# A four-layer kernel on one core: a new order of projection and routing, resident inputs, two shared products moved behind the expert loop, and a different stream of token gathers

### Which function is being tuned?

```
x = x + tanh(g0) * retention(norm(x), ctx, ctx)   # A = max(|sum over batch of Q K^T * decay|, 1); O = A V; group norm; relu(x wg) * Y @ wo
x = x + tanh(g2) * moe(norm(x))                   # 32 experts, top 4 of 4 of 8 groups, capacity 128, plus a shared expert
x = x + tanh(g1) * cross_attention(norm(x), ctx)  # softmax over 64 context tokens, masked
x = x + tanh(g3) * bitnet_ffn(norm(x))            # ternary weights, 8-bit activations, 1024 wide
```

### Which lines change?

Loads: x is loaded by SP in 8 pieces at once, the transposed context by ACT in 8 pieces at once into `ctxT_all`, where it stays (the ring and the second load of it go); weights of the routing follow at once, the experts' weights when the context has landed. The context itself comes later: 12 of 16 tiles after the logits, 4 after the late products, since its space now holds the transposed normed tokens of all items (`xnT8`).

Order: projection and routing are one list on PE, ACT and DVE. V is no longer made with the scores but from step 8 on, beside the making of A and the first items of the routing. On DVE the items lie at lags 39 to 44 (six deep in place of four): `route_a` is cut after part 12, `route_b` in two places, `x1` in three.

Late products: the shared expert is computed in the routing for 6 items (`NSH`), its halves apart; for the last two it is computed after the expert loop, and added in the first steps of the last part. The attention mask moves from POOL (ahead of the gathers) to ACT (after the late products). The rows of token numbers (`te`) are made by ACT in place of DVE. The sums of the ternary weights move into the routing's tail.

Experts: one ACT instruction converts the whole list at once; the rows have four slots per expert of a pair in place of two.

```diff
@@ SP
-            with sp.Fori(0, (NP - 2) // 2) as j:
-                for k in range(2):
-                    i = Item(2 + k, j)
-                    hold(sp, (c_x[k], i.at(8, -8 * k)))
-                    sp.dma_start(x_all[:, tiles(i), :], xv[:, tiles(i), :]).then_inc(c_x[k], 16)
-            sp.wait_ge(v1, NP // 2)
+            load_x(Item(0))
+            sp.dma_start(ident[:, :], a["c_ident"]).then_inc(c_in, 16)
+            sp.dma_start(whT[:, :, :], a["whT"]).then_inc(c_in, 16)
+            load_x(Item(1))
...
+            for n in range(2, NP):
+                load_x(Item(n))
...
-            sp.wait_ge(v1, NP)
+            for n in range(NP):
+                sp.wait_ge(c_ct[n], 16)
             sp.dma_start(upT[:, :, :, :], a["upT"]).then_inc(c_w3, 16)
             sp.dma_start(dnT[:, :, :], a["dnT"]).then_inc(c_w3, 16)
-            sp.dma_start(ctx_all[:, :, :], cv).then_inc(c_ctx, 16)
-            sp.dma_start(ctxT_all[:, :, :], ctv).then_inc(c_ctx, 16)
...
+            for h in range(2):
+                sp.wait_ge(su2[h], NP)
+            sp.dma_start(ctx_all[:, 2 * NSH:NT, :], cv[:, 2 * NSH:NT, :]).then_inc(c_ctx2, 16)
             sp.wait_ge(yc3, NG)
             sp.dma_start(lnw, a["lnw"].to_broadcast([P, I])).then_inc(c_lnw, 16)
@@ POOL
-                (3, route_weights), (0, rstd_shift(sto, lambda i: i.at(4, 4), mv, ve, rs, sh, GN_EPS, rso)),
-                (1, rstd_shift(x2, lambda i: i.at(5, 5), mvx, vex, rsx, shx, LN_EPS, rs2))])
...
-            for b in range(2):
-                ins = pl.tensor_scalar(mnegb[:, :, b, :], msk8[:, :, :], -1.0, -NEG, ALU.add, ALU.mult)
...
+                (4, route_weights), (2, rstd_shift(x2, lambda i: i.at(5, 5), mvx, vex, rsx, shx, LN_EPS, rs2)),
+                (0, rstd_shift(sto, lambda i: i.at(4, 4), mv, ve, rs, sh, GN_EPS, rso))])
@@ gather_tokens
-                    hold(pl, (tixs[e], i.at(1, 1)), *slot_free(t3[e], i))
+                    q = i.c % 4
+                    hold(pl, (tixs, 1), (t3[e], i.c - 3))
@@ ACT
-            load_ring(Item(1), 1)
-            run_steps(act, NP, [(2, p1_v), (0, load_ring_next), (0, p1_t)])
...
-            run_steps(act, NP, [(0, z), (2, relu_shared), (0, affine), (2, square_shared), (1, xn_), (1, copy_xnT),
-                                (1, tanh_logits)])
+            run_steps(act, NP, [
+                (13, affine), (19, early(square_shared)), (14, xn_), (16, token_rows), (14, copy_xnT), (8, p1_v),
+                (14, tanh_logits), (18, early(relu_shared(1))), (0, p1_t), (12, z), (17, early(relu_shared(0))),
+                (17, weight_abs)])
...
             act.wait_ge(ia2, NP)
-            run_steps(act, NG, [(0, token_index(0)), (4, square_h), (2, copy_xeT), (0, token_index(1))])
+            act.activation(tix[:, :], idxf[:, :], ACT.Copy).then_inc(tixs, 1)
+            run_steps(act, NG, [(2, square_h), (0, copy_xeT)])
+
+            for n in range(NSH, NP):
+                for h in range(2):
+                    relu_shared(h)(Item(n), n % 2)
+                square_shared(Item(n), n % 2)
@@ PE
-            run_steps(pe, NP, [(0, p1_t), (1, p1_v), (1, p1_s), (0, p1_p)])
...
-            run_steps(pe, NP, [
-                (1, p2_w), (3, p2_sd), (2, p2_xt), (0, p2_o), (2, p2_lg), (3, p2_pos), (2, p2_su), (1, p2_y),
-                (3, p2_ix), (0, p2_zt)])
+            run_steps(pe, NP, [
+                (15, p2_lg), (20, early(p2_sd(0))), (13, p2_w), (17, p2_ix), (13, p2_zt), (12, p2_o), (0, p1_t),
+                (8, p1_v), (18, early(p2_su(1))), (16, p2_pos), (10, p1_at), (17, early(p2_su(0))), (1, p1_p),
+                (14, p2_xt), (19, early(p2_sd(1))), (2, p1_s), (13, p2_y)])
...
+            for n in range(NSH, NP):
+                for h in range(2):
+                    p2_su(h)(Item(n), n % 2)
+            for n in range(NSH, NP):
+                for tt in (1, 0):
+                    p2_sd(tt)(Item(n), n % 2)
@@ DVE
-            run_steps(dve, NP, [(0, p1_stats), (0, p1_norm), (1, p1_pt)])
...
-                (3, route_b(0)), (0, o_stats), (2, route_a(0)), (3, route_b(1)), (3, shared), (3, route_b(2)),
-                (2, route_a(1)), (3, route_b(3)), (2, route_a(2)), (2, route_a(3)), (2, route_a(4)),
-                (2, route_a(5)), (2, route_a(6)), (2, route_a(7)), (1, x1), (2, route_a(8)), (2, route_a(9)),
-                (2, route_a(10)), (3, add_slots), (2, route_a(11)), (2, route_a(12)), (2, route_a(13)),
-                (2, route_a(14)), (2, route_a(15)), (0, wy), (2, route_a(16))])
+                (44, route_b(2)), (43, route_a(13)), (44, route_b(3)), (43, route_a(14)), (44, route_b(4)),
+                (43, route_a(15)), (43, route_a(16)), (2, p1_norm), (41, x1(0)), (42, route_a(0)), (41, x1(1)),
+                (42, route_a(1)), (41, x1(2)), (44, add_slots), (29, a_blocks), (42, route_a(2)), (42, route_a(3)),
+                (42, route_a(4)), (42, route_a(5)), (47, early(shared)), (42, route_a(6)), (42, route_a(7)),
+                (42, route_a(8)), (42, route_a(9)), (42, route_a(10)), (42, route_a(11)), (42, route_a(12)),
+                (40, wy), (4, p1_pt), (26, a_matrix), (43, route_b(0)), (43, route_b(1)), (39, o_stats),
+                (0, p1_stats)])
@@ route_b, part 3
-                        c(dve.tensor_tensor(te[:, :, :], oh[:, :, :, :].rearrange("p t k e -> p t (k e)"),
-                                            tokid[:, tiles(i), None].to_broadcast([P, 2, TOPK * E]), ALU.mult))
@@ DVE, last part
-                (2, x3), (4, h_(1)), (4, hw_(1)), (0, combine(0)), (3, h_(0)), (6, final(1)), (1, smax), (4, hscale),
+                (0, late_shared), (2, x3), (4, h_(1)), (4, hw_(1)), (0, combine(0)), (3, h_(0)), (6, final(1)), (1, smax), (4, hscale),
```

More of the change, by code:

```diff
@@ L281, in build @@
         c_lnw = sem("ln_weight_in")
-        tixs = [sem(f"token_index{e}") for e in range(2)]
+        tixs = sem("token_indices")
         wns, wqs = sem("route_weight_steps"), sem("ternary_steps")
@@ L353, in xt, with early @@
             return x_all[:, bass.ds(i.at(2, t), 1), :].rearrange("p a d -> p (a d)")
+        def early(stage):
+            return lambda i, s: stage(i, s) if i.c < NSH else None
         def bank(b, *shape):
@@ L622, in square_shared @@
[L622 to L636 removed]
+                hold(act, (lg2, i.at(1, 1)), (ra, RA * (i.c - 1) + 1))
@@ new lines, in token_rows, with weight_abs @@
+            def token_rows(i, s):
+                hold(act, (ra, i.at(RA, RA_MASK)), (ix2, i.c))
+                for tt in range(2):
+                    act.activation(te[:, tt, :], oh[:, tt, :, :].rearrange("p k e -> p (k e)"), ACT.Copy,
+                                   scale=tokid[:, 2 * i.c + tt:2 * i.c + tt + 1]).then_inc(tes, 1)
+            def weight_abs(i, s):
+                n = i.c - 5
+                if n < 0:
+                    return
+                hold(act, (c_w4, 48))
+                act.activation(q_w[:, n, :], wraw[:, n, :], ACT.Abs, accum_out=wabs[:, n:n + 1]).then_inc(wq_a, 1)
@@ L810, in p2_xt @@
             def p2_xt(i, s):
-                last = i.j is None and i.c == NP - 1
-                hold(pe, (xn2, i.at(2, 2)), (aff, i.at(1, 1 if last else 2)))
+                hold(pe, (xn2, i.at(2, 2)), (aff, min(i.c + 2, NP)))
                 for t in range(2):
@@ L826, in p2_lg, with p2_su, stage @@
                 ins.then_inc(lg2, 1)
-            def p2_su(i, s):
-                hold(pe, *free(rl2, i))
-                for n in range(NHS):
-                    for k in range(K):
-                        ins = mm_(psum[:, 6 + n // 2, (n % 2) * 256:(n % 2) * 256 + 256],
-                                  shup[:, k, n * P:(n + 1) * P], xnT[:, s, k, :], k == 0, k == K - 1)
-                ins.then_inc(su2, 1)
-            def p2_sd(i, s):
-                last = i.j is None and i.c == NP - 1
-                hold(pe, (sq2, i.at(1, 1)), (x2, i.at(5, 1 if last else 6)))
-                for t in range(2):
+            def p2_su(h):
+                def stage(i, s):
+                    hold(pe, (xnT2, i.at(1, 1)), (rl2[h], i.c))
+                    for n in range(2 * h, 2 * h + 2):
+                        for k in range(K):
+                            ins = mm_(psum[:, 6 + n // 2, (n % 2) * 256:(n % 2) * 256 + 256],
+                                      shup[:, k, n * P:(n + 1) * P], xnT8[:, i.c, k, :], k == 0, k == K - 1)
+                    ins.then_inc(su2[h], 1)
+                return stage
@@ L957, in stage @@
                 def stage(i, s):
-                    hold(pe, (qT5, i.c + 1), *[(b[0], min(i.c + b[1], NP)) for b in before])
+                    hold(pe, (qT5, i.c + 1), (sa2, NP if w else 0), *[(b[0], min(i.c + b[1], NP)) for b in before])
                     for b in range(2):
```

280 lines of the change are left out of this document (155 added, 125 removed).

### Where does the old version spend its time?

How to read it: one execution, slowest core, us unless ns; L and a number is a source line. 1 busy time by engine, 2 the same in 40 slices (tenths; PEclk the granted TensorE clock), 3 DMA queues, 4 the chain that set the end, 5 groups by cost and what they waited for, 6 DMA issues and landing times.

```text
span 432.6 us, 6083 instructions
## 1 busy us (share of the span) xinstructions
PE 305.3 (71%) x1780; PEld 231.1 (53%) x1780; DVE 301.9 (70%) x940; ACT 212.5 (49%) x384; POOL 185.9 (43%) x310
## 2 busy tenths in 40 slices
PE   2998489999999997348879403558664776667755
PEld 1886367888888776236768202325333344344423
DVE  2463335779787887717668334677999999989981
ACT  1232135334433535313333001557678989799883
POOL 3220121322233211576554177777878777332010
PEclk9998889999999998859899855555869899889898
DMA  5444799300000160035575532222121221100011
GB/s 179 121 139 145 291 436 371 116 27 6 19 25 26 33 284 24 1 79 145 129 160 171 153 103 79 80 73 74 50 74 55 68 85 36 51 26 0 26 46 52
DMA packets 23056, 43.89 MB, mean 101 GB/s; under 512 B 3630, under 2 KB 18416, under 8 KB 22128
## 3 DMA queue, kind: packets, MB, share of 16 engines
q1 hardware_dynamic: 16176, 28.82, 18.7%
q0 software_dynamic: 4672, 12.59, 11.3%
q10 hardware_dynamic: 2176, 2.10, 1.5%
HBM read 35.11 MB, written 8.39 MB: 101 GB/s over the span
## 4 chain that ended last, share of the span: by engine, by line
PE 37%; DVE 27%; issue 12%; DMA 11%; POOL 8%; ACT 5%; SPq 0%; POOLq 0%; DVEq 0%; ACTq 0%
PE psum L726 32%; DMA xn<-xn_dram,tix 6%; POOL big L531 5%; DVE x_all L1247 4%; DVE ham L1314 3%; DVE dnT L1312 3%; DVE upT L1304 2%; ACT rh L558 2%; DMA rh<-in_ctxT_dram 2%; DMA big<-ye_dram,dst_all 1%; DVE x_all L1272 1%; DVE bnx L1018 1%; PE psum L877 1%; DVE bn L1250 1%; DVE x_all L1336 1%
## 5 line engine op out<-in xcount | busy, mean ns | idle before, releaser
L531 POOL DMA_INDIRECT big<-ye_dram,dst_all x64 | 67.5, 1055 | 32.9 <-issue 18.9
L726 PE MATMUL psum<-q_w,rh 128*128 128x512 bf16 x128 | 40.9, 454 | 15.0 <-DVE upT L1304 9.1
L1247 DVE SCALAR_TENSOR_TENSOR x_all<-big,wk_all,x_all 128x256 f32<-128x256 f32 x64 | 31.1, 485 | 19.4 <-DMA big<-ye_dram,dst_all 17.6
L513 POOL DMA_INDIRECT xn<-xn_dram,tix x32 | 32.9, 1028 | 21.4 <-ACT tix L635 9.8
L726 PE MATMUL psum<-shdn,rh 128*128 128x256 f32 x128 | 31.4, 401 | 4.5 <-ACT rh L558 3.5
L917 PE MATMUL psum<-ident,xn 128*128 128x128 f32 x32 | 6.6, 341 | 34.2 <-ACT xn L592 34.2
L726 PEld LDWEIGHTS psum<-shdn,rh 128*128 128x128 f32 x128 | 24.8, 199 | 10.5 <-ACT rh L558 7.0
L726 PE MATMUL psum<-xnT,shup 128*128 128x256 f32 x128 | 29.6, 384 | 0.0
L726 PEld LDWEIGHTS psum<-q_w,rh 128*128 128x128 bf16 x128 | 12.5, 111 | 31.6 <-issue 20.5
L558 ACT ACTIVATE xnT<-psum 128x512 f32<-128x512 f32 x32 | 19.0, 595 | 18.6 <-PE psum L816 9.7
L457 POOL TENSOR_SCALAR vex<-mvx 128x2 f32<-128x2 f32 x16 | 3.6, 226 | 55.6 <-DVE mvx L1021 55.1
(11 more groups left out here) (191 smaller groups left out, 892.5 us busy)
## 6 DMA issues: line engine op xcount, KB each, us to landing
upT<-in_upT_dram SPq DMA_DIRECT2D x1, 4096.0 KB, 12.1
dnT<-in_dnT_dram SPq DMA_DIRECT2D x1, 4096.0 KB, 21.5
ye_dram<-rh SPq DMA_DIRECT2D x16, 256.0 KB, 2.7
rh<-in_ctxT_dram ACTq DMA_DIRECT2D x8, 256.0 KB, 3.1
x_all<-in_x_dram SPq DMA_DIRECT2D x8, 256.0 KB, 2.8
ctx_all<-in_ctx_dram SPq DMA_DIRECT2D x1, 2048.0 KB, 28.3
ctxT_all<-in_ctxT_dram SPq DMA_DIRECT2D x1, 2048.0 KB, 32.8
xn_dram<-xn SPq DMA_DIRECT2D x8, 256.0 KB, 2.1
```

Of the source, the lines that this page charges most:

```text
L513: pl.indirect_dma_start(out=xe[:, s, e, :], out_offset=None, in_=xn_dram[:, :], in_offset=bass.IndirectOffsetOnAxis(ap=tix[:, s, e:e + 1], ...
L531: pl.indirect_dma_start(out=gath[:, s, t * TOPK + k, :], out_offset=None, in_=ye_dram[:, :], in_offset=bass.IndirectOffsetOnAxis(ap=dst_al ...
L726: return pe.matmul(o, l, r, start=first, stop=last, skip_group_check=True)
L1247: c(dve.scalar_tensor_tensor(xt(i, t), gath[:, s, t * TOPK + k, :], w, xt(i, t), ALU.mult, ALU.add))
```

### How long did it take before?

| | us |
|---|---|
| median of 3 runs | 432.96 (429.26 to 433.13) |
| the profiled execution | 435.07 |
| its span, first to last instruction | 432.6 |
| PE, DVE, ACT, POOL busy | 305.3, 301.9, 212.5, 185.9 |
| mean granted clock of PE, share of full speed | 0.862 |

### What happened to the run time?

New time over old: 0.921, so faster.

The changed kernel takes 400.08 us (median of 4 runs, 394.31 to 401.49) against 432.44 for the kernel before in the same session; the ratio is 0.921 (95% interval 0.913 to 0.929), 0.922 (0.918 to 0.926) when it was run again. 392 was predicted, with 378 to 400 as the forecast's own stretch and 409 as the upper end of its range. The profiled execution took 399.65, span 397.8: 34.8 us less than the 432.6 before.

| part (us) | before | after | change | predicted |
|---|---|---|---|---|
| start to first O | 48.96 | 41.75 | -7.2 | -11.2 |
| first O to first gather | 135.2 | 108.7 | -26.5 | -23.6 |
| first gather to last copy of the loop | 59.45 | 57.80 | -1.6 | -6.0 |
| from there to the end | 189.0 | 189.6 | +0.6 | 0 |

The account below looks back on a forecast made before the run. PE was taken to bound projection and routing, DVE close behind; row slots and index conversion the expert loop. 435.07 - 11.2 - 23.6 - 6.0 = 394.3, less 2.1, gave a median of 392 us; forecast stretch 378 to 400, range up to 409.

Parts of the forecast that it names:

- the first rival: Routing: DVE in strict order stalls, a 1.9 us wait staying in each of nine steps; 17 us longer, 409; chance 0.15.
- the sum had 2: Routing: two steps with six or more shared halves keep PE at 13.7 us against 11.7 of DVE: +2.
- The 111.6 of the sum: First O to first gather: 19 + 86.4 + 2 + 3 + 1.2 us, 23.6 less than 135.2.
- 86.4 + 2 + 3: Routing after the first selection: DVE's remaining work 86.4 us, PE-heavy steps 2, bare chain of the drain 3.
- the two V's and the slow product: Projection: two V's ahead of the last scores cost 2.1 us; a lower clock for some 6 us loses 3.
- I take 1 us off its 6.74 ... 10.6: Projection: x piece first in SP's queue, so the first Gram product starts at 10.6 in place of 11.62.
- the bound of 44: Projection: first O at 44 us if the loads set the pace, against 37.8 forecast.
- 31 x 1.40 + 10.0: Expert loop: 31 gather spacings of 1.40 us, then 10.0 from last gather to loop end, kept from before.
- the predicted 53.4: Expert loop: first gather to end of loop 53.4 us in place of 59.4, 6.0 less.
- The rival of slow gathers: Expert loop: gathers stay 1.74 us apart as DVE gets denser; loop 4.5 us longer, 403; chance 0.10.
- The rival of a low clock: Routing: PE at its lower clock throughout makes it about 195 us, total 475, slower than before; chance 0.03.
- The sign of a late x: Start: the prediction is wrong if x or context lands late.

Follow-up runs that it names:

- half_shared: Changed kernel with part of the shared expert's up and down products left out for the six early items, 27.7 us less PE work in the routing: 395.09 us.
- rows_on_dve: Changed kernel with the token rows of the list product made by DVE again (0.42 us per item) and not by ACT: 403.20 us.
- wait_moved: Changed kernel with DVE waiting for the tanh of the gates at its first use, not ahead of its whole list: 400.14 us.
- x_first: Changed kernel with the context pieces issued from SP, each behind the x pieces needed before it, and not all from ACT: 397.16 us.
- best6: Changed kernel with x ahead of context, later tanh wait, conversion and last list product moved ahead, four slots for experts' output rows: 391.09 us, ratio 0.906.
- small_stores: Changed kernel with 15 of 16 parts of the experts' output stores left out, each store moving 8 of 128 partitions: 394.02 us.
- none_late: Changed kernel without late products: all eight items' shared products in the routing, context loaded in one piece: 410.26 us, ratio 0.949.

### Why the prediction came out as it did

**The bound of the routing: right, and the largest term right within 3 us.** The step was taken as DVE's at 11.0 us; in the middle the selections start 10.9 us apart:

```profile
59.05 0.20 DVE L1141 TENSOR_SCALAR sig<-lgt 128x64 f32<-128x64 f32 x1 [0.32 <-ACT lgt L569]
...
67.61 0.19 DVE L1141 TENSOR_SCALAR sig<-lgt 128x64 f32<-128x64 f32 x1
...
78.52 0.19 DVE L1141 TENSOR_SCALAR sig<-lgt 128x64 f32<-128x64 f32 x1
```

DVE's waits from 60 to 147 are 1.8 us in all:

```profile
DVE whT L1207 <- PE psum L747: 1.1, 1, 1.1
DVE idxf L1233 <- PE psum L747: 0.7, 1, 0.7
```

so the stalls that the first rival feared did not come, and `half_shared` puts all that PE still costs at 1.9, where the sum had 2. The 111.6 of the sum became 108.7 like this: the first selection came 17.3 us behind O and not 19; from there to the end of the last slot sum it took 88.7 and not 91.4 (86.4 + 2 + 3); the conversion then waited 1.5 for its turn on ScalarE, which the sum had left out; from its start to the first gather it took 1.2, as taken. `half_shared` and `rows_on_dve` tested the reason itself.

**Projection: the pace right, the start mis-sized by 4.8 us.** Pace, the two V's and the slow product were as worked out: from the first product to DVE's first step on the scores, the landmarks of the sum, it took 38.95 - 15.42 = 23.5 us, 24.1 predicted, and from there to the first O 2.8, 3.1 predicted. The failing step is "I take 1 us off its 6.74 ... 10.6", with the loads taken as leaving room. The estimate behind it held: x and context had landed by 17.08, when SP, which waits for the context, issues the experts' weights. But the pieces, queued at the same time, landed late together. Issue to landing of the x pieces, before and after:

```profile
x_all<-in_x_dram SPq DMA_DIRECT2D x8, 256.0 KB, 2.8
...
x_all<-in_x_dram SPq DMA_DIRECT2D x8, 256.0 KB, 9.5
```

The first piece was there by 4.47 (`wait_moved`), but the first normalisation stands behind the second, which came at 10.1. From 5 to 10 us the DMA engines' busy share is 0.92, where it was 0.58. ACT's context pieces, under way at the same time, are one half of the longer landing: with them behind x it is 6.2 (`x_first`). The other half is left even then, and so are 1.9 of the 4.8 us in `best6`, whose first Gram product starts at 12.46. That these come from eight x pieces queued at once is likely, but no run spreads them out. So the case for which I gave the bound of 44, "if the loads set the pace", came in part: the loads set the start and not the pace. I had chosen near the other end from the mean share of a stretch that had spread its loads out. The Trainium skill has this rule ("DMA: Bandwidth & Descriptors", "Issuing engines are not separate DMA queues"): transfers started by different engines run on the same 16 DMA engines and interleave. This trace and `x_first` agree (x landing 9.5 us with the context issued from ScalarE beside it, 6.2 with it behind).

**Expert loop: the wrong limit.** The forecast was 31 x 1.40 + 10.0. The first factor was right (1.37). The 10.0 was taken over from the old loop as the way from the last gather to the end, and it was 15.3, because in the new loop the last gather doesn't set the end. In the middle the rows land 1.84 us apart where they are issued 1.30 apart, with the DMA engines busy 0.99 from 180 to 185; two gathers make a pair, so pairs fall back to one in 3.7 us there, and PE works the backlog off at 2.4. `small_stores` shows that the stores are part of it: 5.1 us of the loop, and 0.30 of the 0.54 us by which a landing exceeds its issue. The other 0.24 are there without stores and stay open; the last section has a pattern for them. That `small_stores` comes near the predicted 53.4 is partly luck, for its gathers are issued 1.33 us apart and its last one is 11.6 from the end. The old trace had the sign: a DMA share of 0.54 over the loop is a mean, and I didn't ask what it would become when the same bytes are asked for faster. The rival of slow gathers was wrong on its own ground: 1.30 us stayed the rule, from 165 to 170 beside a DVE that is busy 4.86 of 5 us. The rule named beside it (the Trainium skill, "SBUF — State Buffer", "SBUF: two separate sides") would let such gathers wait for VectorE. With a quarter of the ternary work the mean spacing is 1.34 in place of 1.37, but it is 1.33 in `wait_moved` with all of it, so no run here shows that rule at work.

**Behind the loop: right.** The late products fit into the gap, the second gathers hide the norm weight, and the last part takes 189.6. `none_late` shows them worth 10 to 12 us. My working had their gain as PE time taken out of the routing; the runs put nearly half of it on ScalarE's order ahead of the index conversion and none on the routing's pace; that the rest is PE's work ahead of the first expert pair is argued and not shown.

**Clock.** The rival of a low clock didn't come: 1.00, its upper level of 2.4 GHz, in the stretches from 68 to 150. Only after the first gather does it fall (0.62 from 155 to 160, so mostly the lower level, 1.2 GHz), after PE had waited for rows. The sign that the prediction named for it, more than ten us at the lower level after the first O, was badly drawn: the last part alone, which the change hardly touches, shows 0.79 before and after. The sign of a late x did come.

### What carries over to other kernels?

When a change makes one stream faster, ask of the resource that it shares what its share becomes at the new rate, not what its mean was: loads that had been spread out took 9.5 us to land in place of 2.8 once they were let go, and gathers that had been held back up to 9.1 (median of five) in place of 5.3. An instruction on which the next part waits (one conversion of 0.2 us) has to be looked for in its engine's list: what stands ahead of it there, and what that waits for, cost more here than the work that seemed to be in the way. And the time from the last request to the end carries over only as long as requests set the end.

### What did the runs show of the hardware?

The DMA engines' busy share is no measure of what they move: 0.99 at 139 GB/s from 180 to 185, 0.55 at 158 from 165 to 170. Part of that is the gathers themselves, for without stores they still show 0.86 at 84 GB/s (180 to 185 of `small_stores`) after 0.47 at 111 GB/s (165 to 170).

It may hang on what is gathered. Counted from the reference's routing on these inputs, the experts 14 to 23 get 12, 0, 12, 0, 1, 59, 0, 0, 40 and 0 tokens and the experts 24, 30 and 31 over 990; the index of an empty slot is 0, so an empty expert's gather reads the same row 128 times. Early in the loop, gathers of empty experts land in 3.8 to 4.4 us (experts 0, 2, 5 and 8 of the changed kernel), that of expert 1, with 1033 tokens, in 2.9, and the landings rise from 4.5 to 9.5 just in the stretch of experts 14 to 23. The order of landing says the same: in the changed kernel a gather of an expert with under 60 tokens lands 1.8 us (median of 19) behind the one before it, that of an expert with over 150 tokens 0.4 (median of 12); the experts 13, 28 and 30 do not fit. If that is the cause, the ten nearly empty experts in a row are why the middle of the loop falls behind even without stores. No run changed the indices, so this is a pattern and not a shown cause; giving the empty slots different rows would test it.
